# Layer 0 with its eight PSUM banks divided 4 / 2 / 2 in place of 3 / 2 / 3

## The chip, the cores and the metric

The kernel runs on one core of a Trainium2 chip. The metric is the device time of one execution in microseconds (us). A core has TensorE (PE, matmuls), VectorE (DVE), ScalarE (ACT), GpSimd (POOL) and SyncE (SP, which here only starts DMAs). Each engine takes its own instructions in the order in which they are written, and engines wait for each other with semaphores. PE writes only to PSUM: eight banks of 128 partitions x 512 fp32 values. A bank is filled by PE, read out by DVE or ACT, and may then be filled again.

## The reference, cut to what matters

Two layers over x of 8 batches x 256 tokens x 128 channels. The change concerns layer 0 alone, whose two halves share the input:

```
L0 attention (gated slot attention), 8 heads of 16 channels, 64 slots:
  q, k = silu(x Wq), silu(x Wk);  v = x Wv;  f = sigmoid(x Wf1 Wf2);  s = 1 - f
  scan 1: hk = hk * f + k s^T ;  ok = q hk ;  qv = softmax(ok)
  scan 2: hv = hv * f + s v^T ;  ov = qv hv
  out = rmsnorm_per_head(ov * sigmoid(x Wg1 Wg2)) * norm_w @ Wo
L0 experts: 16 routed (top 8) and 1 shared:
  y = sum_e mix[e] * ((silu(x Wg[e]) * (x Wu[e])) @ Wd[e])
x1 = x + attention * silu(y)                    (layer norm ahead of both halves)
layer 1 (encoder and local attention) reads x1
```

## The kernel before, in words

Layer 0 (`layer0`) computes everything in chunks of 8 tokens and groups of 64, so that both scans become matmuls and one short scan over chunks on DVE. Batches (256 tokens, two tiles of 128) go one after the other, and three streams of work are interleaved on the engines.

* **g, slot attention** (`slot_attention`). For each batch PE does, in this order: `x_t` (transposes x), `fg1`, `qk`, `kv`, `f0`/`f1`, `gate`, `mid0`, `mid1`, `decay`, `near`, `spread0`, `spread1`, then four `state` jobs in two halves each (L424; each fills one bank for the key state and one for the value state, and DVE scans both at L863), four `state_t` transposes (L437, of the key states), `slots0`, `slots1`, `w_t0`, `w_t1`, `q_t0`, `q_t1`.
* **r, read-out** (`read_out`). `near_v` (L495), `far0`, `far1` (L510), `read` (L524), `og_t` (L531), `attn` (L538) of a batch, after its `q_t`; DVE then writes x1, and SP stores it.
* **m, the experts** (`moe`). `route`, then `in0`, and for e = 1 to 16 the pair `in(e)`, `out(e-1)`, and last `out16`. `in(e)` (L551, L552) puts gate and up products into one bank. ACT takes a tanh of the gate half (L683), DVE multiplies twice (`hid(e)`, L951 and L953), which empties the bank. `out(e)` (L560) multiplies by the down weights into another bank, which ACT empties with the mixing weight (`weigh(e)`, L692); POOL adds it to y (L774).

Each stream owns a set of PSUM banks (`Banks`). Its jobs take the banks in turn: job n uses bank n mod (number of banks), and `wait_free` makes PE wait until the job that had the bank before has been emptied. A batch has 34 g jobs that take a bank, 9 r jobs and 35 m jobs (`route`, 17 in, 17 out).

The order in which an engine goes through its streams is written out by hand as a string, one letter for each step of a stream (`TURNS0`, walked by `turns`): `g`, `r`, `m`, and `n` for the layer norm of x, which is done two batches at a time. An engine never leaves this order: an instruction that waits holds up everything behind it on its engine. The first step of stream m on PE waits for the DMAs of all expert weights. SP's string orders the DMAs that spread k and v into chunks (`g`) and those that store x1 (`r`); one of these steps, that of batch 1, also loads the last quarter of x.

Layer 0 ends when SP's last store has landed; layer 1 begins after it.

Of the kernel before, what the change touches and what calls it, by code (L numbers as in the profile page):

```python
# [13 lines left out]
B = 8  # L14
# [187 lines left out]
def layer0(nc, x, x1, w, const, psum):  # L202

    NP, NQ = B // 2, 2 * NT
    ctx = ExitStack()
    with ctx:
        def sb(name, *shape):
            return ctx.enter_context(nc.sbuf_tensor(name, list(shape), F32))

        def sem(name):  # L210
            return ctx.enter_context(nc.semaphore(name))
# [32 lines left out]
        slots, slot_q = sb("slots", P, NT, HM), sb("slot_q", P, NT, HM)  # L244
# [27 lines left out]
        g_jobs = (["x_t", "fg1", "qk", "kv", "f0", "f1", "gate", "mid0", "mid1", "decay", "near0", "near1"]  # L272
                  + [f"spread{i}{a}" for i in range(2) for a in range(2)]
                  + [f"state{j}{r}" for j in range(NB) for r in range(2)]
                  + [f"state_t{g}" for g in range(NG)]
                  + ["slots0", "slots1", "w_t0", "w_t1", "q_t0", "q_t1"])
        r_jobs = ["near_v0", "near_v1", "far00", "far01", "far10", "far11", "read", "og_t", "attn"]
        m_jobs = ["route"]
        for e in range(E + 1):
            m_jobs += [f"in{e}"] + ([f"out{e - 1}"] if e else [])  # L280
        m_jobs += [f"out{E}"]
        G = Banks(ctx, nc, "slots", psum[0:3], [(b, j) for b in range(B) for j in g_jobs])
        R = Banks(ctx, nc, "read", psum[3:5], [(b, j) for b in range(B) for j in r_jobs])
        M = Banks(ctx, nc, "moe", psum[5:8], [(b, j) for b in range(B) for j in m_jobs])
        SN = {n: sem(f"n_{n}") for n in ("var", "rstd", "xn", "step")}
        SG = {n: sem(f"g_{n}") for n in ("qk_tanh", "k_tanh", "v_copied", "q_heads", "chunks0", "chunks1", "half0", "half1", "exp", "softplus", "tanh_f", "slot_w",
                                         "sub", "slot_exp", "slot_q", "den", "step")}
# [3 lines left out]
        with nc.Block() as block:  # L291
            @block.sync
            def _(sync):
# [8 lines left out]
                def slot_attention():  # L302
                    for b in range(B):
                        G.wait_emptied(sync, (b, "kv"))
                        if b:
                            G.wait_filled(sync, (b - 1, f"state{NB - 1}1"))
                        for chunk in range(CT):
# [21 lines left out]
            def _(pe):  # L329
                def slot_attention():  # L330
                    pe.wait_ge(loads, N_LOADS)
                    pe.wait_ge(wide_loads, N_FG)
                    for b in range(B):
                        h = xn_t[:, b % 2]
                        job = (b, "x_t")
                        G.wait_free(pe, job)
                        pe.wait_ge(SN["xn"], b // 2 + 1)
                        for t in range(NT):
                            last = pe.transpose(G.tile(job)[:, t * P:(t + 1) * P], xn[:, NT * (b % 2) + t, :], ident[:])
                        G.is_filled(last, job)  # L340
                        yield
                        G.wait_emptied(pe, job)
                        job = (b, "fg1")
# [136 lines left out]
                def read_out():  # L480
                    pe.wait_ge(scaled, 1)
                    for b in range(B):
# [4 lines left out]
                        for i in range(2):  # L487
                            R.wait_free(pe, (b, f"near_v{i}"))
                        for t in range(NT):
                            for j in range(NB):  # L490
                                for g in range(2):
                                    for i in range(2):
                                        rows, own = slice(GM * i, GM * (i + 1)), slice(GRP * g, GRP * (g + 1))
                                        at = (t * NB + j) * GRP
                                        last = pe.matmul(R.tile((b, f"near_v{i}"))[own, at:at + GRP], slot_w_t[rows, t, j, own], slot_q_t[rows, t, j, own],  # L495
                                                         start=True, stop=True)
                                        if t == NT - 1 and j == NB - 1 and g == 1:
                                            R.is_filled(last, (b, f"near_v{i}"))
                        yield
                        for j in range(NB):  # L500
                            G.wait_emptied(pe, (b, f"state{j}1"))
                        for t in range(NT):
                            for i in range(2):
                                R.wait_free(pe, (b, f"far{t}{i}"))
                            for j in range(NB):
                                for g in range(2):
                                    for i in range(2):
                                        rows, own = slice(GM * i, GM * (i + 1)), slice(GRP * g, GRP * (g + 1))
                                        n = 2 * t + g
                                        last = pe.matmul(R.tile((b, f"far{t}{i}"))[own, j * P:(j + 1) * P], slot_q_t[rows, t, j, own],  # L510
                                                         v_state[rows, j, n:GDK * NCH:NG], start=True, stop=True)
                                        if j == NB - 1 and g == 1:
                                            R.is_filled(last, (b, f"far{t}{i}"))
                            yield
# [27 lines left out]
                def moe():  # L542
                    pe.wait_ge(loads, N_LOADS)
                    pe.wait_ge(expert_loads, N_EXPERTS)
                    for b in range(B):
                        h = xn_t[:, b % 2]

                        def experts_in(e):
                            job = (b, f"in{e}")
                            M.wait_free(pe, job)  # L550
                            pe.matmul(M.tile(job)[:, 0:T], w_in_t[:, e, 0, :], h, start=True, stop=True)  # L551
                            M.is_filled(pe.matmul(M.tile(job)[:, T:2 * T], w_in_t[:, e, 1, :], h, start=True, stop=True), job)  # L552

                        def experts_out(e):
                            job = (b, f"out{e}")
                            M.wait_free(pe, job)
                            M.wait_emptied(pe, (b, f"in{e}"))
                            n = (E + 1) * b + e
                            for t in range(NT):
                                last = pe.matmul(M.tile(job)[:, t * D:(t + 1) * D], hid[:, n % 2, t * P:(t + 1) * P], w_down_t[:, e, :], start=True, stop=True)  # L560
                            M.is_filled(last, job)
# [423 lines left out]
def layer1(nc, x1, out, wa, wf, const, psum):  # L985
# [7 lines left out]
    with ctx:  # L993
# [808 lines left out]

TURNS0 = {
    "sync": (
        "ggrgrggrgrgrgrrr"),
    "tensor": (
        "ggggmmggmmmmgggmmggmgmmggmmmgmgmmmmggmmggmmggggggggmmmmgggrgggrmggrmmmrgggmmggmgrmrgmgmmggggggggggggggmmmmgggr"
        "gggmrggrmmmrgggmmggmmgmmgmgmmgmgmmmmgrgmmmmgrgmmmgggmgggggmmmmgmgggggrggrrgggmmgmrgmgmmgmgmmmggmmgmgmmmggmmggm"
        "mggmmgmmmgmmmggrmmgmggrmmgggmggrmrmmgggrmgmmgmmgmgmgmmmgrgmmmmggmmggmmggggmmgmmmgmmmggrmmgmggrmmgggmggrmrmmggg"
        "rmgmmgmmgmgmgmmmgrgmmmmggmmggmmggggmmgmmmgmmmggrmmgmggmmgggrmggrmmmrggmmgrmmgmrmmgmmmgmmgmgmmmggmmggmmmmggmmmm"  # L1810
        "ggmmgggmmgmmggmrgrgggggmmmmgmmmgmrmmmrgmgmmgrmmmgrmmmgmmmmgmmmmgmmgmrmmmgmgrggggmmggggmmgmmmgmmmggmmmmgmmgmmrm"
        "mmrmmrmmmrmmmmmmrr"),
    "scalar": (
        "ggggmmgmgggmmgggmmmmmmmmmmmmmmmmmmgggggmgggmgggmmgggmggggmmgggmmmmrmmmmggggmgmgggmgggmmgggmggggmmgggmmmmmmmmmm"
        "mmmmmrmmmmmmmgggmggmmggggggmmgmggggggmgggmmmmmmmmmmmmmmmmmmggmmggmmmmmgmmmgggmmgrmggmggmgmmggggmmmgggmmmmmmmmm"
        "mmmmmmmmmggggmmmmmgmmmgggmmgrmggmggmgmmggggmmmgggmmmmmmmmmmmmmmmmmmggggmmmmmgmmmgggmmgmggrmggmgmmggggmmgmmgmgm"
        "mmmmmmmmmmmmmmmmmmmmmmmggmmggmmgmmmgggrggggmggmmmmgmmmgmggmmmgmmmggmmmmmmmmmmmmmmmmmrmmmmmmmggggmmmmmgmmmggmmm"
        "gmmgmgmmmmmmmmmmmmmmmmrm"),
    "gpsimd": (
        "nnggmmmmmmmmmmmmgmgnmrmmmmmgmgmrmmmmmmmmmmmmmggnmmrmmmmmmmmmmmmmmmggmmmmmmmmmmmrmmmmmmggmmmmmmmmmmmrmmmmmmggmm"  # L1820
        "mmmmmmrmmmmmmmmmgmgmmmmmmmmmmmrmmmmmmmmmmmmmmmmmmmmrmm"),
    "vector": (
        "nnnggmmmmmmmgggggmggmmggmmggmggmggmmggggmgnrrmggrrnrrrrrmgggmggrmggrggrggmggmggmmmmggggmgmrrggrrrrrrrmgggmggmm"
        "ggrmggmmggmmggmmggmmgggggnrmrggrrmnrrmrmmmrrrgggrgmggmgmggmgmgmgmggmgmrmmgmgmgmgmggrgrmmmrrmmrrmrmrgggmggmggrm"
        "ggmmrggmggmggmmrmgmrgmgmgmgngrgrmmmrrmmrrmrmrgggmggmggrmggmmrggmggmggmmrmgmrgmgmgmggrgmrmmmmrrrmrrmrmgggmrmrgm"
        "ggmgmrgmggmgmgmgmgmgmrmggmgmgmgmmmggmrmrmmrrrrmrmmrgrrmggmmggrmmggmrmmggrmggmgmgmmggmmrmgmgmmgmgmgmmrrmrrrmrrm"
        "rmrmmrrr"),
}

TURNS1 = {  # L1830
# [33 lines left out]
def build(nc, x, w0, attn1, ffn1, tables0, tables1, x1, out):  # L1864
    with ExitStack() as ctx:
        psum = [ctx.enter_context(nc.psum_tensor(f"bank{i}", [P, 512], F32)) for i in range(8)]
        layer0(nc, x, x1, w0, tables0, psum)
        layer1(nc, x1, out, attn1, ffn1, tables1, psum)
# [62 lines left out]
```

## Time and profile before

| | us |
|---|---|
| median of 3 runs (lowest to highest) | 1294.76 (1294.68 to 1295.83) |
| the profiled execution | 1299.84 |
| its span on the core | 1297.7 |
| part of the span until layer 1's first DMA is issued | 547.5 |
| PE busy / DVE busy / ACT busy over the whole span | 1109.6 (86%) / 975.6 (75%) / 654.3 (50%) |

The profile lists for each engine how long it was busy, and for each idle stretch which engine released it. The granted clock (PEclk) is the share of full speed that TensorE's clock was given; it has two levels, 1.2 and 2.4 GHz, so that 0.50 is a stretch at the lower one.

### The profile page before, as it was taken

To read this page: it belongs to the slowest core of one execution; us is meant where nothing else is said; L and a number is where in the kernel's file an instruction comes from. 1 tells how busy PE (TensorE), PEld (TensorE's weight loads), DVE (VectorE), ACT (ScalarE), POOL (GpSimd) and SP (SyncE) were. 2 spreads that over 40 slices of the span, in tenths; PEclk is the share of its full clock that TensorE was granted. 3 is DMA by queue.
4 is the path that set the end of the run, shared out by engine and by line. 5 is a ranking of instruction groups with operands and counts; after the bars stand their busy time and mean duration, and the time that the engine had idled before them with its cause. 6 is when DMAs were issued, how large, how long until landed. Compare 5 with 4: busy or idle time off the path is not lost.

```text
span 1297.7 us, 26750 instructions
## 1 busy us (share of the span) xinstructions
PE 1109.6 (86%) x10208; PEld 824.0 (64%) x10224; DVE 975.6 (75%) x2240; ACT 654.3 (50%) x1244; POOL 508.0 (39%) x498
## 2 busy tenths in 40 slices
PE   3897998999999998628778998898999999988965
PEld 2676676877777777415556766576666675666653
DVE  2587787778778777557687977877878897879763
ACT  2562655566565664214445564655556546545422
POOL 3131323324233331354444744544364435445221
PEclk9898999999999998868899998999999999989998
DMA  5000000000000000170000000000000000000000
GB/s 162 7 10 6 10 2 21 2 14 4 13 6 9 6 9 6 33 279 4 8 11 9 12 11 11 11 12 3 9 11 12 1 11 11 9 19 20 9 21 17
DMA packets 24844, 27.32 MB, mean 21 GB/s; under 512 B 8416, under 2 KB 20080, under 8 KB 24208
## 3 DMA queue, kind: packets, MB, share of 16 engines
q1 hardware_dynamic: 24288, 24.84, 6.8%
q8 instruction: 83, 1.36, 0.5%
q10 hardware_dynamic: 432, 0.79, 0.2%
q14 instruction: 41, 0.34, 0.1%
HBM read 16.11 MB, written 2.10 MB: 14 GB/s over the span
## 4 chain that ended last, share of the span: by engine, by line
PE 28%; DVE 18%; ACT 4%; DMA 3%; issue 3%; SPq 1%; POOL 1%; POOLq 0%; DVEq 0%; ACTq 0%
PE bank L1257 4%; PE bank L1229 3%; PE bank L1221 2%; DMA l_s<-l_x 2%; DVE l_sq L1702 2%; PE bank L1267 2%; PE bank L1373 2%; PE bank L1381 1%; DVE sim_max L1728 1%; DVE l_sq L1708 1%; DVE sim L1734 1%; DVE norm L1698 1%; PE bank L1319 1%; DVE l_qk L1710 1%; DVE e_n L1094 1%
## 5 line engine op out<-in xcount | busy, mean ns | idle before, releaser
L774 POOL TENSOR_TENSOR y<-y,part 128x256 f32<-128x256 f32 x128 | 95.6, 747 | 253.8 <-ACT part L692 252.8
L1563 POOL TENSOR_TENSOR l_turned<-l_qk,l_rot 128x256 f32<-128x256 f32 x128 | 108.4, 878 | 98.2 <-ACT l_qk L1440 98.2
L692 ACT ACTIVATE part<-bank,mix 128x128 f32<-128x128 f32 x272 | 85.1, 367 | 89.8 <-PE bank L560 87.0
L1567 POOL TENSOR_TENSOR rnorm<-norm,half_pow 128x16 f32<-128x16 f32 x32 | 106.9, 3339 | 3.2 <-DVE norm L1699 2.2
L1257 PE MATMUL bank<-l_w,l_h 128*128 128x512 f32 x192 | 95.9, 623 | 12.5 <-DMA l_w<-L_ffn_w 7.8
L1546 POOL TENSOR_TENSOR e_rstd<-e_var,half_pow 128x4 f32<-128x4 f32 x32 | 36.3, 1133 | 164.9 <-DVE e_var L1090 164.8
L560 PE MATMUL bank<-w_down_t,hid 128*128 128x128 f32 x544 | 90.7, 291 | 9.7 <-DVE hid L953 8.3
L560 PEld LDWEIGHTS bank<-w_down_t,hid 128*128 128x128 f32 x544 | 77.1, 195 | 29.0 <-issue 16.4
L683 ACT ACTIVATE tanh_g<-bank 128x256 f32<-128x256 f32 x136 | 52.8, 388 | 77.8 <-PE bank L552 67.2
L551 PE MATMUL bank<-xn_t,w_in_t 128*128 128x256 f32 x272 | 86.6, 401 | 0.6 <-issue 0.6
L552 PE MATMUL bank<-xn_t,w_in_t 128*128 128x256 f32 x272 | 82.5, 385 | 0.0
L951 DVE SCALAR_TENSOR_TENSOR hid<-tanh_g,bank 128x256 f32<-128x256 f32 x136 | 56.1, 412 | 25.8 <-ACT tanh_g L683 24.6
L1473 ACT ACTIVATE sim_t<-bank 128x512 f32<-128x512 f32 x64 | 37.4, 596 | 62.9 <-PE bank L1306 62.6
L1221 PE MATMUL bank<-e_h,e_w 128*128 128x512 f32 x128 | 64.9, 620 | 2.5 <-ACT e_h L1420 2.0
L1257 PEld LDWEIGHTS bank<-l_w,l_h 128*128 128x128 f32 x192 | 33.8, 196 | 51.9 <-issue 20.4
L953 DVE TENSOR_TENSOR hid<-hid,bank 128x256 f32<-128x256 f32 x136 | 57.2, 421 | 4.7
L1267 PE MATMUL bank<-layer_tables,l_qk 128*128 128x128 f32 x256 | 37.9, 292 | 26.0 <-DVE l_qk L1710 25.5
L1698 DVE TENSOR_REDUCE norm<-l_sq 128x16 f32<-128x1024 f32 x32 | 38.9, 1215 | 27.6 <-ACT l_sq L1444 27.5
L552 PEld LDWEIGHTS bank<-xn_t,w_in_t 128*128 128x128 f32 x272 | 52.9, 194 | 7.5
L1440 ACT ACTIVATE l_qk<-bank 128x512 f32<-128x512 f32 x64 | 37.9, 598 | 33.4 <-PE bank L1257 33.2
L424 PE MATMUL bank<-kv_chunks,to_mid 64*64 64x128 f32 x1024 | 44.7, 290 | 9.7 <-DVE k_state L863 6.3
L1267 PEld LDWEIGHTS bank<-layer_tables,l_qk 128*128 128x128 f32 x256 | 31.3, 151 | 33.4 <-DVE l_qk L1710 30.8
(266 smaller groups left out, 2994.4 us busy)
## 6 DMA issues: line engine op xcount, KB each, us to landing
l_v<-l_v SPq DMA_DIRECT2D x32, 130.0 KB, 2.3
l_w<-L_ffn_w SPq DMA_DIRECT2D x2, 1557.0 KB, 12.4
e_w<-L_attn_w SPq DMA_DIRECT2D x2, 1536.0 KB, 8.7
w_in_t<-L_ffn_w_in SPq DMA_DIRECT2D x4, 512.0 KB, 5.6
kv_chunks<-kv SPq DMA_DIRECT2D x128, 16.0 KB
w_down_t<-L_ffn_w_down SPq DMA_DIRECT2D x4, 256.0 KB, 5.9
x<-attn SPq DMA_DIRECT2D x32, 32.0 KB
x_loc<-x SPq DMA_DIRECT2D x4, 256.0 KB, 6.2
```

The source lines that it names most:

```text
L551: pe.matmul(M.tile(job)[:, 0:T], w_in_t[:, e, 0, :], h, start=True, stop=True)
L552: M.is_filled(pe.matmul(M.tile(job)[:, T:2 * T], w_in_t[:, e, 1, :], h, start=True, stop=True), job)
L560: last = pe.matmul(M.tile(job)[:, t * D:(t + 1) * D], hid[:, n % 2, t * P:(t + 1) * P], w_down_t[:, e, :], start=True, stop=True)
L692: last = act.activation(part[:, n % 2, t, :], M.tile(job)[:, t * D:(t + 1) * D], ACT.Copy, scale=mix[:, p, t, e:e + 1])
L774: ins = pool.tensor_tensor(y[:, p], y[:, p], part[:, n % 2], ALU.add)
L951: dve.scalar_tensor_tensor(hid[:, n % 2, :], tanh_g[:, n % 2, :], 1.0, M.tile(job)[:, 0:T], ALU.add, ALU.mult).then_inc(SM["hid"], 1)
L953: M.is_emptied(dve.tensor_tensor(hid[:, n % 2, :], hid[:, n % 2, :], M.tile(job)[:, T:2 * T], ALU.mult), job)
L1221: bank.is_filled(pe.matmul(bank.tile(job)[:], w1[:, k * P:(k + 1) * P], e["h"][:], start=True, stop=True), job)
L1257: Lo.is_filled(pe.matmul(Lo.tile(job)[:], l_h[:, t * P:(t + 1) * P], l_w[:, lf, a * INNER:(a + 1) * INNER], start=True, stop=True), job)
L1267: last = pe.transpose(Lo.tile(job)[:, j * P:(j + 1) * P], src, ident[:])
L1563: last = pool.tensor_tensor(turned[:, t, hs, to], qk[:, t, hs, src], by, ALU.mult)
L1567: pool.tensor_tensor(rnorm[:, t, :], norm2[:, t, :], half_pow[:], ALU.pow).then_inc(SL["rnorm"], 1)
```

## The change

Slot attention gets four banks in place of three, the experts get two in place of three, and the read-out keeps two (others than before). The five strings of `TURNS0` are replaced by others. No instruction of any engine is added, removed or altered: each string has as many letters of each kind as before. Layer 1 is not touched.

```diff
-        G = Banks(ctx, nc, "slots", psum[0:3], [(b, j) for b in range(B) for j in g_jobs])
-        R = Banks(ctx, nc, "read", psum[3:5], [(b, j) for b in range(B) for j in r_jobs])
-        M = Banks(ctx, nc, "moe", psum[5:8], [(b, j) for b in range(B) for j in m_jobs])
+        G = Banks(ctx, nc, "slots", psum[0:4], [(b, j) for b in range(B) for j in g_jobs])
+        R = Banks(ctx, nc, "read", psum[4:6], [(b, j) for b in range(B) for j in r_jobs])
+        M = Banks(ctx, nc, "moe", psum[6:8], [(b, j) for b in range(B) for j in m_jobs])
...
     "sync": (
-        "ggrgrggrgrgrgrrr"),
+        "ggrgrgrgrggrgrrr"),
     "tensor": (
-        "ggggmmggmmmmgggmmggmgmmggmmmgmgmmmmggmmggmmggggggggmmmmgggrgggrmggrmmmrgggmmggmgrmrgmgmmggggggggggggggmmmmgggr"
...
+        "gmmmggggmmgmmmmmggmmggmmggmmggmmggmmggmmggmmggmmgggmmgmmggmmgggrmmggmmgmgmgrmrggmmggmmrggmmgggmmgmmggmmggmmmmg"
...
     "vector": (
-        "nnnggmmmmmmmgggggmggmmggmmggmggmggmmggggmgnrrmggrrnrrrrrmgggmggrmggrggrggmggmggmmmmggggmgmrrggrrrrrrrmgggmggmm"
...
+        "nnnmmmmmmggmmmmgggmgggmggmggmggmggmgmgmgmggmgnrmrngmgmmmmrrrmrrrmgggmggggmrmggmggmggmggmrrmgmgmggmrgmgmgmrrrrr"
...
```

Spelled out, PE's order in some places (the digit ahead of the point is the batch):

```
start, before:     g0.x_t fg1 qk kv | m0.route in0 | f01 gate | in1 out0 in2 out1 | mid0
start, after:      g0.x_t | m0.route in0 in1 | fg1 qk kv f01 | out0 in2 | gate | out1 in3 out2 in4 out3 | mid0
batch 1, before:   g1.state0a | m1.route | state0b | in0 in1 | state1a ... state3b, state_t0 to 3, slots0, slots1, w_t0, w_t1 | out0 in2
batch 1, after:    g1.state0a 0b 1a | in5 out4 | 1b | in6 out5 | 2a 2b | in7 out6 | 3a 3b | in8 out7 in9 out8 | state_t0 to 3 | in10 out9 | slots0
batch 4, after:    g4.state0a 0b | m3.out16 m4.route | 1a | in0 | 1b 2a | in1 | 2b | r3.read | 3a 3b | out0 in2 out1 | state_t0
batch 7, before:   g7.state0b | m6.out15 r6.og_t m6.out16 m7.route in0 | state1a | in1 | state1b | r6.attn | 2a 2b 3a 3b | out0 in2 | state_t0
batch 7, after:    g7.state0a | m6.in13 out12 | 0b | r6.far1 | in14 out13 | 1a 1b | in15 out14 | 2a 2b | in16 out15 | 3a 3b | out16 m7.route in0 | state_t0
end, before:       g7.q_t1 | out8 in10 | near_v | out9 in11 out10 | far0 | in12 out11 | far1 | in13 out12 in14 | read | out13 in15 out14 in16 out15 out16 | og_t attn
end, after:        g7.q_t1 | r6.attn | in6 out5 | near_v | in7 out6 | far0 | in8 out7 | far1 | in9 out8 | read | in10 out9 in11 out10 in12 out11 | og_t | in13 out12 | attn | in14 out13 in15 out14 in16 out15 out16
```

On DVE the end reads, after: near_w twice, `hid7`, far and its sum, `hid8`, far and its sum, `hid9`, read, `hid10`, `hid11`, og, `hid12` to `hid16`, silu, attn. The load of the last quarter of x is released by DVE's `attn` step of batch 1; from there to the statistics of that quarter DVE has, before, `qk`, `kv`, near_w twice and a routing step, and after, `den`, `hid12`, the normalising of two batches, `qk`, `hid13`, `kv`. On ACT, between the relu of `f0`/`f1` of batch 0 and the exp and ln that `mid0` waits for, there stand two tanh and three weigh steps of the experts, in place of one tanh.

## Rows read from the trace of the kernel before

**Rows 1.** Windows: stages from one `x_t` to the next, and after the last `q_t1`

```profile
core 0: us, PE busy (x) PEld busy (x) DVE busy (x) ACT busy (x) POOL busy (x), PEclk, DMA share, GB/s
78.51:133.28 54.77, 46.46 (x639) 35.84 (x640) 43.22 (x94) 25.79 (x55) 12.58 (x14) 0.91 0.04 9
133.28:190.67 57.39, 54.02 (x703) 42.39 (x704) 44.57 (x79) 33.51 (x78) 18.82 (x22) 1.00 0.03 7
314.20:375.67 61.47, 58.12 (x718) 46.45 (x719) 49.61 (x105) 35.82 (x84) 19.49 (x23) 0.97 0.04 8
441.45:517.75 76.30, 71.11 (x782) 56.80 (x782) 57.98 (x127) 43.59 (x110) 25.06 (x31) 0.96 0.04 9
517.75:543.30 25.55, 20.22 (x263) 16.12 (x262) 17.93 (x39) 9.65 (x29) 9.56 (x11) 0.96 0.01 2
```

**Rows 2.** Windows: four stretches of 10 us, same columns

```profile
110.00:120.00 10.00, 4.99 (x78) 3.67 (x71) 8.53 (x19) 0.07 (x1) 0.00 (x0) 0.72 0.05 13
120.00:130.00 10.00, 9.59 (x155) 8.99 (x156) 5.92 (x14) 3.51 (x8) 0.00 (x0) 0.77 0.01 3
200.00:210.00 10.00, 6.46 (x56) 4.93 (x57) 8.85 (x26) 6.70 (x10) 1.04 (x1) 0.83 0.14 26
490.00:500.00 10.00, 7.28 (x77) 5.67 (x78) 9.12 (x23) 1.40 (x4) 0.40 (x1) 0.66 0.00 0
```

**Rows 3.** Waits of PE from 30 to 547 us: total, times, longest

```profile
PE bank L560 <- DVE hid L953: 8.3, 17, 1.6
PE bank L424 <- DVE k_state L863: 6.3, 5, 1.5
...
PE bank L510 <- DVE near_w L897: 4.1, 3, 1.7
...
PE bank L404 <- DVE qk_near L840: 3.0, 3, 1.0
```

**Rows 4.** Waits from 194 to 206 us, all engines

```profile
DVE stats L791 <- DMA x_all<-L_attn_x: 3.2, 1, 3.2
```

**Rows 5.** Groups by line in layer 0: busy us, mean ns, idle before

```profile
L863 DVE TENSOR_TENSOR_SCAN k_state<-bank,chunk_decay 128x512 f32<-128x512 f32 x32 | 39.1, 1221 | 9.0 <-PE bank L424 9.0
```

**Rows 6.** Timeline of the start: start us, duration us, engine, line

```profile
16.42 0.43 SPq L300 DMA_DIRECT2D w_down_t<-L_ffn_w_down  x1
...
20.66 0.69 PE L345 MATMUL bank<-xn_t,w_fg 128*64 128x256 f32 x1 [1.82 <-ACT xn_t L595]
...
25.28 0.66 PE L567 MATMUL bank<-gate_t,xn_t 128*128 128x16 f32 x4
...
34.84 2.83 PE L374 MATMUL bank<-softplus,tables 128*128 128x512 f32 x4 [2.27 <-ACT softplus L630]
```

**Rows 7.** DMA issues: KB each, median us from issue to landing

```profile
w_down_t<-L_ffn_w_down SPq DMA_DIRECT2D x1, 64.0 KB, 6.7
```

**Rows 8.** Timeline of the end of layer 0

```profile
522.87 2.03 PE L510 MATMUL bank<-v_state,slot_q_t 64*64 64x128 f32 x32
...
529.33 0.61 PE L560 MATMUL bank<-w_down_t,hid 128*128 128x128 f32 x4
...
529.78 0.60 PE L551 MATMUL bank<-xn_t,w_in_t 128*128 128x256 f32 x2
...
530.21 0.59 PE L552 MATMUL bank<-xn_t,w_in_t 128*128 128x256 f32 x2
...
534.57 0.60 PE L551 MATMUL bank<-xn_t,w_in_t 128*128 128x256 f32 x2
...
537.07 0.68 PE L560 MATMUL bank<-w_down_t,hid 128*128 128x128 f32 x4 [0.55 <-DVE hid L953]
...
542.85 0.42 DVE L935 SCALAR_TENSOR_TENSOR attn<-attn,x_all 128x256 f32<-128x256 f32 x1
...
547.52 0.34 SPq L1100 DMA_DIRECT2D layer_tables<-tables  x1
```

More of the change, by code:

```diff
@@ L1804 @@
     "sync": (
-        "ggrgrggrgrgrgrrr"),
+        "ggrgrgrgrggrgrrr"),
     "tensor": (
-        "ggggmmggmmmmgggmmggmgmmggmmmgmgmmmmggmmggmmggggggggmmmmgggrgggrmggrmmmrgggmmggmgrmrgmgmmggggggggggggggmmmmgggr"
-        "gggmrggrmmmrgggmmggmmgmmgmgmmgmgmmmmgrgmmmmgrgmmmgggmgggggmmmmgmgggggrggrrgggmmgmrgmgmmgmgmmmggmmgmgmmmggmmggm"
-        "mggmmgmmmgmmmggrmmgmggrmmgggmggrmrmmgggrmgmmgmmgmgmgmmmgrgmmmmggmmggmmggggmmgmmmgmmmggrmmgmggrmmgggmggrmrmmggg"
-        "rmgmmgmmgmgmgmmmgrgmmmmggmmggmmggggmmgmmmgmmmggrmmgmggmmgggrmggrmmmrggmmgrmmgmrmmgmmmgmmgmgmmmggmmggmmmmggmmmm"
@@ L1811 @@
-        "ggmmgggmmgmmggmrgrgggggmmmmgmmmgmrmmmrgmgmmgrmmmgrmmmgmmmmgmmmmgmmgmrmmmgmgrggggmmggggmmgmmmgmmmggmmmmgmmgmmrm"
-        "mmrmmrmmmrmmmmmmrr"),
-    "scalar": (
[L1814 to L1818, printed above, removed]
+        "gmmmggggmmgmmmmmggmmggmmggmmggmmggmmggmmggmmggmmgggmmgmmggmmgggrmmggmmgmgmgrmrggmmggmmrggmmgggmmgmmggmmggmmmmg"
@@ new lines @@
+        "gggmmgmmgmmggrmmgrggmmggmmggmmgrmmrgmggmgrgmmmgggmmggmmggmmggmmggmmgggmmrgmmggmmgrmmggrmmggmmggmmgrmmrggmmggmm"
+        "rgmgmgrgggmmmggmmggmmmmggggmmggmmggmmgrmmggrmmggmmggmmgrmmrggmmggmmrggmmggmmgmggmgrggmmmggmmgggmmgmmggmmgrmmgg"
+        "rmmggmmggmmgrmmrggmmggmmrggmmggmmggmmggmmgmgmggggggmmgmgrmmgmmgggmmggmmgmmgrmmmmggmmrggmmrggmmrgmmgggmmrmmrmmg"
+        "gmmgmgmggggggmmgmgmmgmmggggmmggmmgrmmmmggmmggmmrrgmmgmmrgmmgrmmggmmggmmggmmmggmgggrgmmgmgmmmmgrmmgrmmrmmrmmrmm"
+        "rmmmmmmrmmrmmmmmmm"),
@@ new lines @@
+    "scalar": (
+        "gmmggmggmmgmgmmgmmgmmggmmmmmmmmmmmmggmmggmmgmmgggmmgggmmggmgmmmggggmmgmmggmmmmmmmmmmmmmmggggmmmmgmmgggrmmgggmm"
+        "ggmmggmmgggmgmmmggmmmmmmmmmmmmggmmggmmgmmgggmmgrmmggmmggmmggmmgggmmgmmggmmmmmmmmmmmmmmggggmmgmmgggmmgrmmggmmgg"
+        "mmggmmgggmmgmmggmmmmmmmmmmmmggmmggmmmgmgggmmgrmmggmmggmmggmmgggmmgmmggmmmmmmmmmmmmggggmmgmmgggmmgmmgggmmggmmgm"
+        "mggmmgmmrgmmggmmmmmmmmmmmmmmmmggggmmgmmgggmmgmmggggmmggmmggmmgmmgmmrggmmmmmmmmmmmmmmmmmmggggmmmgmmmgggmmgrmmgm"
+        "mmmmmmmmmmmmmrmmmmmmmmmm"),
@@ L1819 @@
     "gpsimd": (
-        "nnggmmmmmmmmmmmmgmgnmrmmmmmgmgmrmmmmmmmmmmmmmggnmmrmmmmmmmmmmmmmmmggmmmmmmmmmmmrmmmmmmggmmmmmmmmmmmrmmmmmmggmm"
-        "mmmmmmrmmmmmmmmmgmgmmmmmmmmmmmrmmmmmmmmmmmmmmmmmmmmrmm"),
+        "nngmgmmmmmmmmmmmmmmmmnggmmmmrmmmmmmmmmmgmgmmmmmmmmmmrmmmmgmgmnmmmmmmmmmrmmmmgmgmmmmmmmmmrmmmmmgmgmmmmmmmmmmmmr"
+        "mgmgmmmmmmmmmmmmmmmrmggmmmmmmmmmmmmmmrmmmmmmmrmmmmmmmm"),
     "vector": (
-        "nnnggmmmmmmmgggggmggmmggmmggmggmggmmggggmgnrrmggrrnrrrrrmgggmggrmggrggrggmggmggmmmmggggmgmrrggrrrrrrrmgggmggmm"
@@ L1824 @@
[L1824 to L1827, printed above, removed]
+        "nnnmmmmmmggmmmmgggmgggmggmggmggmggmgmgmgmggmgnrmrngmgmmmmrrrmrrrmgggmggggmrmggmggmggmggmrrmgmgmggmrgmgmgmrrrrr"
@@ L1828 @@
+        "mmgmgmmmgggmgggmggmggmggmgrmrrgmrgmgrmgrmrgmngmgnmrrrrmrmgggrggmgmgmrmmmggmggmggmggmrrmggmgrmgrmrgmgmgmrrrrmrm"
+        "gggmgggmgggrmgmgmgmmmggmgrmrrmggmgrmgrmrgmngmgmrrrrmrmgggmgggmggmggmgggmgmgmrmmmggmgrmgrmrmgggmrrmmmrmgggmrgrg"
+        "mgrgmrrmrgmggmgggmgmgmrmmmggmgrmgrmggmrgrmmmmgrgmgrgmrggmrgrmrgmggmggmgggmrmrmrmmmgrmgmgrmgrmrgmrrmrrrmrrrmrmm"
+        "rmmmmmrr"),
 }
```

## The prediction

> **What bounds the kernel now.** I read the windows first, cut at each batch's `x_t` on PE, to see whether PE or DVE sets the pace; then the granted clock in them; then PE's waits; then the timeline at both ends. Layer 1 is untouched, and its first DMA is issued at 547.52 [rows 8], so only those 547.5 us of the span are in play.
>
> In layer 0 PE sets the pace. In a steady batch it is busy 58.12 of 61.47 us, DVE 49.61 [rows 1]. The reader should see two kinds of loss in the windows. One is idle PE: 517.75 to 543.30 has 5.3 us of it, the stage of batch 1 (78.51 to 133.28) 8.3. The other is the clock, which falls to its lower level behind a stall: it averages 0.91 in the stage of batch 1, 0.97 in the steady one, 1.00 in 133.28 to 190.67, the stage with the least idle time for its work [rows 1]. A stall thus costs itself and half of the busy time that PE then spends at 1.2 GHz. Since the change moves only order and banks, its worth is the stalls that it takes out, less those that it puts in.
>
> **What it removes.** With three banks, `state` job j+1 needs the bank of the key state of job j, so PE waits for that scan (1.22 us [rows 5]); with four it needs only the scans of job j-1. That wait is 6.3 us in 5 places [rows 3]. It hurts where no expert work stands between the states. Batch 1 has such a run, and 110 to 120 shows it: PE busy 4.99 of 10, DVE 8.53. The clock is 0.72 there and 0.77 in the next 10 us [rows 2]. Idle time is 5.0; the lower clock I price at 1.1 in the first window (about half of the 2.8 that 0.28 x 10 would be, since PE idles meanwhile) and 2.3 (0.23 x 10) in the second: 8.4 together. The new order has five expert pairs in that run. Batch 7's run, 490 to 500: idle 2.7, clock 0.66, 0.34 x 10 = 3.4 less a fourth for idle time, 2.6: 5.3 together [rows 2]. It too gets expert pairs.
>
> In 200 to 210 PE is idle for 3.5 us and the clock 0.83, 1.7 more [rows 2], 5.2 together; with it goes some 1 us of idle just before. The cause is not a bank: DVE waits 3.2 us for the last load of x [rows 4], and far and hid steps are queued behind it. In the new order two hid steps and the normalising step stand between the step that releases this load and the statistics, which gives the load its time, so I count 6.
>
> `far` follows `near_v` on PE with at most one expert product between, and waits up to 1.7 us for the eviction, 4.1 in 3 places [rows 3], each followed by a clock of 0.97 over a batch (0.03 x 61.5 = 1.8 [rows 1]). In the new order an expert pair or more stands between: 4.1 + 2 x 1.8 = 7.7. `spread0` waits for a bank that `near` holds, 3.0 [rows 3]; with four banks it doesn't. And 0.9 of the 6.3 is outside the two runs. In all 8.4 + 5.3 + 6 + 7.7 + 3.0 + 0.9 = 31 us.
>
> **What it adds at the start.** `route`, `in0` and `in1` now stand ahead of `fg1`, and `route` waits for all expert weights. The last of these DMAs is issued at 16.42 and lands 6.7 later [rows 6, 7], at 23.1, where `fg1` began at 20.66 [rows 6]. So PE idles 2.4 us more; the three jobs then take about 2.6 (`route` 0.66 [rows 6], two in at 0.87 [rows 8], and gaps), which is only moved. The softplus of batch 0 has two weigh and one tanh step more ahead of it on ACT, and `mid0`, at 34.84 before after a wait of 2.3 [rows 6], should begin near 40; PE fills that with two more experts. Net +3, between 0 (if the experts fill it all) and +6 (if the clock falls a second time).
>
> **What it adds at the end.** With two banks a job shares its bank with the job two before, so `in(e)` waits until `hid(e-1)` has emptied the bank, where with three it waited for `out(e-3)`. A bare expert is then a chain: from `in16` at 534.57 to `out16`, which waits for `hid16`, at 537.07 [rows 8]: 2.5 us, against 0.87 + 0.45 = 1.3 of PE work (out at 529.33, in at 529.78, its second half at 530.21 [rows 8]). After the last `q_t1` the old order has 7 in-jobs left, the new one 11. Counting from there: `attn` of batch 6 and the wait for `hid5` 1.2; the cadence with `near_v` 2.5; two with a far of 2.03 [rows 8] 3.5 each; one with read 3.6; one with DVE's five read steps ahead of `hid10` 3.2; five bare ones 12.5; then `hid16`, `out16`, weigh, y, tanh, silu and the two last DVE steps 6.5. That makes 36.5, against 517.75 to the last DVE step's end, 542.85 + 0.42 [rows 8], 25.5. Of the 11.0 more, 4 in, 3 out and one `attn` (3.5 + 1.4 + 1.0 = 5.9) are work done earlier before. Net +5, from 2 (if the last pairs are hidden) to 9 (if PE, busy a little over half of this stretch, falls to 1.2 GHz).
>
> **What it adds in between.** The same rule of two banks holds for all 136 experts: `in(e)` and `out(e-1)` now both wait for `hid(e-1)`, in DVE's queue. Three banks let `in(e)` run ahead; the waits on hid were 8.3 us in 17 places [rows 3], 0.06 an expert. In a batch an expert has 61.47 / 17 = 3.6 us, over the 2.5 of the chain, so the wait is short unless DVE is late. DVE in its turn is 81% busy, and a scan of 1.22 can stand ahead of a hid. Batch 4 shows the tightest place: from `state0a` to `state_t0` DVE has 8 scans, far, four routing steps and three hid, about 16 us with 9.8 of scans, where PE has about 13. Bounds for the extra wait: nothing, and 55 us, one scan ahead of every third hid (1.22 x 136 / 3). I take 0.1 us an expert, 14 us, near the 0.06 that a row shows; the cover is g or r work of 1 us or more between two pairs, which stands in most places.
>
> The row for this is 0.06 us an expert with three banks [rows 3]. The Trainium skill, Perfetto Trace Analysis, section Identifying Performance Opportunities, says that the same gap repeating on the engine that should be saturated can mean that PSUM is too small for the next tile. By that rule a bank taken from the experts, the most frequent jobs, returns as a gap at each of them; that is the slower case below. The trace so far bears it out only for the states, where 5 waits repeat.
>
> The read-out keeps two banks and POOL the same work; I cost both at nothing, since POOL is idle for more than half of a batch.
>
> **Sum.** -31 + 3 + 5 + 14 = -9, and 1 more since stalls taken out let the batches behind them start at the full clock: -10. The profiled execution of 1299.84 would become 1289.8; it stands 5.1 above the median shown, so the predicted median is 1294.76 - 10 = 1284.8.
>
> **Rivals.**
> (a) The coupling of experts and DVE costs more. It decides at (31 - 8) / 136 = 0.17 us an expert; at 0.25 it is 34 us, and the time 1294.8 - 31 + 8 + 34 = 1306. For it: DVE at 81%, in strict order. Against it: 3.6 us an expert for a chain of 2.5.
> (b) The stalls go, but DVE is late in other places in their stead (scans and routing steps coincide in batches 3 to 6), and the sum is about nothing: 1294.8. For it: 85% busy DVE in 110 to 120 while PE was idle. Against it: the stage 133.28 to 190.67 ran at a full clock with interleaved states.
> (c) The coupling is free and both ends cost half: -31 + 4 = -27, 1268. For it: most pairs have g work between. Against it: the plain chain at the end can't be hidden.
> That the change doesn't do what it says is excluded: banks and orders are in the code.
>
> **How the numbers follow.** Forecast 0.52 (its own range 1273 to 1291), (a) 0.24, (b) 0.12, (c) 0.12. This kernel's measurement can tell about 0.2%, 2.6 us, from no change. Faster is the forecast and (c), with a little of (b): 0.65; same 0.12; slower 0.23. The range of 8 in 10 leaves out half of (c) and half of (a): 1270 to 1304.
>
> **What would show it.** Right: in 100 to 130 no stretch with PE half idle beside busy scans; the waits of L424 for k_state and of L404 for qk_near under 2 us together; no wait of DVE for x; mean clock near 0.98 in the middle. `fg1` near 26 and `mid0` near 40. After the last `q_t1`, some 36 us, with PE waiting for hid at nearly every expert. Layer 1's first DMA near 537. Wrong: waits on hid over 30 us in all, or batches longer than 61 us at the same PE work.

## The result, and the profile after

After the change the kernel takes 1303.39 us (median of 7 runs, 1301.16 to 1304.47) where before took 1295.83 in the same session (7 runs, 1294.01 to 1299.96): a ratio of 1.0052, 95% interval [1.0038, 1.0067]. That is some 7 us slower; the forecast was 10 us faster.

The execution of before that stands ahead of the prediction (1299.84) had more time at the low clock than most; a second profile of the same kernel, 1293.89, lies nearer the median of 1295.8, and "before" below means that one unless the first is named. In it layer 1's first DMA is issued at 541.22, in after at 548.09, so the 7 us lie in layer 0.

After, windows cut as in [rows 1] (us, then busy us of PE, PEld, DVE, ACT, POOL with instructions, granted clock, DMA share, GB/s): three stages from one `x_t` to the next (batches 0, 1 and 5), the end, the whole of layer 0, and the four stretches of [rows 2].

```profile
18.28:79.43 61.15, 50.70 (x506) 39.80 (x509) 38.30 (x85) 34.06 (x78) 14.91 (x21) 1.00 0.10 31
79.43:138.87 59.44, 54.45 (x703) 44.17 (x704) 48.44 (x109) 34.09 (x80) 18.69 (x23) 1.00 0.03 6
316.83:373.62 56.79, 53.47 (x692) 42.55 (x693) 45.08 (x93) 32.37 (x76) 14.23 (x19) 1.00 0.04 9
507.65:543.84 36.19, 26.04 (x294) 21.31 (x293) 21.29 (x47) 13.11 (x39) 12.31 (x14) 0.98 0.02 5
18.28:543.84 525.56, 467.42 (x5728) 374.19 (x5744) 401.76 (x847) 287.04 (x681) 155.92 (x187) 1.00 0.05 11
110.00:120.00 10.00, 8.50 (x117) 6.56 (x108) 9.08 (x15) 3.02 (x9) 5.07 (x4) 1.00 0.01 2
120.00:130.00 10.00, 8.90 (x107) 8.23 (x108) 7.09 (x13) 4.97 (x13) 2.18 (x3) 1.00 0.01 2
200.00:210.00 10.00, 9.83 (x124) 7.60 (x126) 7.86 (x25) 8.23 (x17) 6.98 (x9) 1.00 0.21 48
490.00:500.00 10.00, 9.53 (x217) 8.91 (x218) 9.32 (x24) 3.47 (x9) 0.40 (x1) 1.00 0.01 3
```

Before (the second profile), the start, the stage of batch 1, the end, and the whole of layer 0:

```profile
18.29:73.98 55.69, 47.58 (x488) 36.01 (x489) 36.21 (x79) 30.67 (x67) 12.66 (x17) 1.00 0.10 33
73.98:128.21 54.23, 46.35 (x640) 35.23 (x639) 43.22 (x94) 25.76 (x55) 12.55 (x14) 0.91 0.05 9
511.51:536.97 25.46, 20.15 (x263) 16.11 (x262) 17.93 (x39) 9.63 (x29) 9.54 (x11) 0.96 0.01 2
18.29:536.97 518.68, 470.88 (x5744) 368.71 (x5744) 399.57 (x847) 287.60 (x681) 156.85 (x187) 0.98 0.05 11
```

The whole of layer 0 is the line to read first, but its two forms are not yet comparable: 5728 matmuls in after, 5744 in before, though both kernels run the same ones. The trace of after lacks the 16 matmuls of L462, two in each batch; only their weight loads are in it. Before (second profile), then after:

```profile
L462 PE MATMUL bank<-no_bias x16: 389/390/391, 65.8 to 503.0; 128*128 128x512 bf16 x16
```

```profile
L462 PEld LDWEIGHTS bank<-no_bias x16: 95/96/96, 69.7 to 496.9; 128*128 128x128 bf16 x16
```

In after there are also, from 30 to 547 us, 16 short idle gaps of PE on "issue" (the profile shows nothing that it waited for); the second profile of before has none:

```profile
PE bank L551 <- issue: 1.4, 9, 0.2
PE bank L454 <- issue: 0.8, 3, 0.3
PE bank L560 <- issue: 0.5, 3, 0.2
PE bank L524 <- issue: 0.3, 1, 0.3
```

These 3.0 us are the missing matmuls, so they are busy time (the first profile of before lacks the same 16). With them PE's busy time went from 470.9 to 470.4 us and its idle time from 47.8 to 55.1: the 6.9 us are idle time. The stalls that the prediction aimed at are gone: where [rows 2] show a clock of 0.72, 0.77, 0.83 and 0.66 there now stands 1.00 in all four, and PE is busy 8.5 to 9.8 us of 10. The waits say what came instead. PE's waits from 30 to 547 us in after (us, times, longest), to be laid beside [rows 3]:

```profile
PE bank L551 <- DVE hid L953: 25.0, 39, 1.4
PE bank L374 <- ACT softplus L630: 5.5, 3, 2.2
PE bank L424 <- PE bank L424: 4.9, 24, 0.2
PE bank L560 <- DVE hid L953: 2.5, 2, 1.5
PE bank L437 <- DVE k_state L863: 2.4, 4, 0.7
...
PE bank L424 <- DVE v_state L863: 1.5, 2, 0.8
...
PE bank L510 <- DVE far L905: 0.9, 1, 0.9
```

And in before (second profile):

```profile
PE bank L560 <- DVE hid L953: 8.2, 17, 1.2
PE bank L424 <- DVE k_state L863: 6.3, 5, 1.5
PE bank L510 <- DVE far L905: 4.9, 2, 4.5
PE bank L510 <- DVE near_w L897: 4.1, 3, 1.7
PE bank L476 <- DVE slot_q L876: 3.5, 8, 0.9
...
PE bank L404 <- DVE qk_near L840: 3.0, 3, 1.0
...
PE bank L374 <- ACT softplus L630: 2.3, 1, 2.3
```

`in` jobs (L551) now wait for the hid step of the expert before, 39 times and never longer than 1.4 us: the bank that they need is the one that this step empties. The end of layer 0 shows the bare chain (PE, ACT and DVE lines picked from the timeline; start us, us):

```profile
537.21 0.70 PE L551 MATMUL bank<-xn_t,w_in_t 128*128 128x256 f32 x2 [0.94 <-DVE hid L953]
...
538.38 0.38 ACT L683 ACTIVATE tanh_g<-bank 128x256 f32<-128x256 f32 x1 [1.44 <-PE bank L552]
538.79 0.42 DVE L951 SCALAR_TENSOR_TENSOR hid<-tanh_g,bank 128x256 f32<-128x256 f32 x1 [1.64 <-PE bank L560]
...
539.25 0.42 DVE L953 TENSOR_TENSOR hid<-hid,bank 128x256 f32<-128x256 f32 x1
...
539.82 0.68 PE L560 MATMUL bank<-w_down_t,hid 128*128 128x128 f32 x4 [1.03 <-DVE hid L953]
```

From 537.21 to 539.82 is 2.6 us for an expert with 1.3 us of work on PE.

### The profile page after: what moved, and what is told of

The parts are those of the page before. It is cut to its first block, busy times and chain, and to the rows that moved or that the text cites. A ratio compares the mean times of both kernels' runs of the same rounds, so it can differ in the third digit from the quotient of the medians.

```text
span 1299.4 us, 26759 instructions
## 1 busy us (share of the span) xinstructions
PE 1102.0 (85%) x10208; PEld 824.1 (63%) x10224; DVE 978.6 (75%) x2240; ACT 652.5 (50%) x1244; POOL 506.9 (39%) x498
## 4 chain that ended last, share of the span: by engine, by line
PE 27%; DVE 18%; ACT 4%; DMA 3%; issue 3%; SPq 1%; POOL 1%; POOLq 0%; DVEq 0%; ACTq 0%
PE bank L1257 4%; PE bank L1229 3%; PE bank L1221 2%; DMA l_s<-l_x 2%; DVE l_sq L1702 2%; PE bank L1267 2%; PE bank L1373 2%; PE bank L1381 1%; DVE l_sq L1708 1%; DVE sim_max L1728 1%; DVE sim L1734 1%; DVE norm L1698 1%; PE bank L1319 1%; DVE l_qk L1710 1%; DVE e_n L1094 1%
## 5 line engine op out<-in xcount | busy, mean ns | idle before, releaser
L551 PE MATMUL bank<-xn_t,w_in_t 128*128 128x256 f32 x272 | 93.4, 425 | 27.1 <-DVE hid L953 25.0
L951 DVE SCALAR_TENSOR_TENSOR hid<-tanh_g,bank 128x256 f32<-128x256 f32 x136 | 56.6, 416 | 57.5 <-ACT tanh_g L683 34.4
L560 PEld LDWEIGHTS bank<-w_down_t,hid 128*128 128x128 f32 x544 | 81.2, 192 | 12.4 <-DVE hid L953 3.7
L560 PE MATMUL bank<-w_down_t,hid 128*128 128x128 f32 x544 | 84.5, 278 | 3.0 <-DVE hid L953 2.5
L552 PE MATMUL bank<-xn_t,w_in_t 128*128 128x256 f32 x272 | 81.9, 383 | 0.0
L551 PEld LDWEIGHTS bank<-xn_t,w_in_t 128*128 128x128 f32 x272 | 42.7, 191 | 58.6 <-DVE hid L953 41.2
L552 PEld LDWEIGHTS bank<-xn_t,w_in_t 128*128 128x128 f32 x272 | 52.5, 193 | 7.4
```

Source lines behind the costliest of these rows:

```text
L951: dve.scalar_tensor_tensor(hid[:, n % 2, :], tanh_g[:, n % 2, :], 1.0, M.tile(job)[:, 0:T], ALU.add, ALU.mult).then_inc(SM["hid"], 1)
```

## The experiments

Times are medians; each ratio is against before, run beside the kernel on the same chip (1295.42 for the first four, 1295.77 for the next three, 1295.56 for the last three).

**Before, again.** No edit.

> The kernel before, once more, for a second profiled execution. In the first pair of traces layer 1's first DMA is issued at 547.5 us before and 548.1 after, 0.6 apart, while the medians are 7.6 apart; the profiled execution of before took 1299.84, the median of its other runs 1295. Theory A (the prediction was made from an execution that lost more to stalls and the lower clock than most, so that the gain of taking them out was sized too high): this trace shows layer 1's first DMA near 543, and a mean clock in layer 0 above the 0.96 of the first trace. Rival B (layer 0 is the same in each execution, and the change makes layer 1 longer): again 547, and the difference between the medians lies behind it.

Ratio 1.0 [0.9983, 1.0017], 1296.65 us (12 runs, 1293.89 to 1300.33). Its profile put layer 1's first DMA at 541.22 instead of 547.52, while layer 1 itself took the same (750.2 and 750.5; after 751.3). Theory A holds, and the change must be read against this profile. By the first one layer 0 seemed unchanged, and the whole loss would have had no place.

**The new orders with the old banks.**

```diff
-        G = Banks(ctx, nc, "slots", psum[0:4], ...
-        R = Banks(ctx, nc, "read", psum[4:6], ...
-        M = Banks(ctx, nc, "moe", psum[6:8], ...
+        G = Banks(ctx, nc, "slots", psum[0:3], ...
+        R = Banks(ctx, nc, "read", psum[3:5], ...
+        M = Banks(ctx, nc, "moe", psum[5:8], ...
 (and four turns of PE moved forward, so that three banks suffice)
```

> The new five orders on the old banks, 3/2/3; four steps of PE's order are moved forward (three by two places or less), which three banks for slot attention need. Theory A1 (the two banks of the experts cost the gain): PE's waits for hid fall from 27.5 us to 8 to 14, the state waits for k_state come back with 3 to 6 us, and the time is 1288 to 1295. Rival A2 (the new orders themselves are worse, at both ends above all, and the banks matter little): 1300 to 1306, with waits for hid still over 20 us and the stretch after the last q_t1 still 36 us.

1329.47 us, ratio 1.0247 [1.0221, 1.0273]; neither theory. With the third expert bank back, PE's waits of L560 for hid are 4.7 us, but the states need the fourth slot bank:

```profile
PE bank L424 <- DVE k_state L863: 19.7, 14, 2.6
```

That is 23 us of waits for hid less and 20 us for the states more. It does not explain why the layer is 28 us longer than in after (553.36 against 525.56): the waits for softplus are 8.6 instead of 5.5, others grew as well, and PE is busy 486.24 us, 16 longer, at a granted clock of 0.97.

**The old orders with the new banks.** The same three lines the other way round in before, and seven turns of PE moved.

> The old five orders on the new banks, 4/2/2; seven steps of PE's order are moved forward by one place, which two banks for the experts need. Theory A1: an order that runs the in-jobs ahead pays for the lost third bank at most experts: waits for hid from 8 to 35 us or more, 1310 to 1325. Rival A2: within 5 us of before, 1291 to 1300.

1431.44 us, ratio 1.1037 [1.101, 1.1064], far beyond both ends. The old orders let `in` jobs run ahead, which two banks do not allow:

```profile
PE bank L551 <- DVE hid L953: 91.9, 56, 3.5
```

PE's busy time rose too, by 51 us (521.86, at a granted clock of 0.91).

From these two: neither half of the change stands alone. In after the new orders hide all but 25.0 of the 91.9.

**After with the old start.** `route`, `in0` and `in1` go behind `fg1`, `qk` and `kv` again (the first turns of PE, ACT and DVE):

```diff
-    "tensor": "gmmmgggg...
+    "tensor": "ggggmmmg...
```

> The changed kernel with the first eight steps of PE and ACT and the first eleven of DVE put as in the old orders: fg1, qk, kv ahead of route, in0, in1. If the wait of route for the expert weights (4.5 us in the trace of after) costs at the end of layer 0 what it costs there, 2 to 4 us less than the changed kernel: 1299.5 to 1301.5. Rival: the experts fill the time behind it, within 1 us of the changed kernel.

1302.35 us, ratio 1.0045 [1.003, 1.006], 1 us under after: the rival holds. `x_t` of batch 1 came at 79.50 (after: 79.43). The 4.5 us that `route` waits for expert weights thus cost nothing that the old start would save: in its stead PE waits there 1.8 us for the transposed input and 1.5 more for hid, and is busy 1 us longer.

**One pool of banks, new orders.** The three streams' banks become one pool; a string lists, in the order in which PE fills them, which bank each job takes: the one emptied longest ago in after's trace.

```diff
-        G = Banks(ctx, nc, "slots", psum[0:4], [...])
-        R = Banks(ctx, nc, "read", psum[4:6], [...])
-        M = Banks(ctx, nc, "moe", psum[6:8], [...])
+        pool = Pool(ctx, nc, psum, BANKS0)
+        G = PoolBanks(pool, "slots", [...])
+        R = PoolBanks(pool, "read", [...])
+        M = PoolBanks(pool, "moe", [...])
```

> The new orders as they are, but the eight banks are one pool: each job, in the order in which TensorE fills them, is given the bank that was emptied longest ago in the trace of after. No expert's in-job then has to take the bank of the in-job before it. Theory C (the coupling of experts to hid is the price of the change): the 25.0 us of waits for hid on line 551 fall under 5; a part comes back on line 560, where each out-job still needs its own hid; layer 1's first DMA comes 12 to 20 us earlier than 548, and the kernel takes 1283 to 1291. Rival D (VectorE and ScalarE set the pace of the experts, the bank only shows it): line 560 takes over what line 551 loses, TensorE's idle time in layer 0 stays near 58, and the kernel takes 1299 to 1305.

1287.34 us (1286.32 to 1288.32), ratio 0.9928 [0.9905, 0.9951]: 16 us faster than after and faster than before as well. Its lines stand 22 lower (L573 is L551, L582 is L560, L396 is L374). Layer 0's window and waits of PE from 18 to 545 us:

```profile
18.20:530.21 512.01, 469.83 (x5744) 373.26 (x5744) 397.41 (x847) 285.69 (x681) 156.13 (x187) 0.98 0.05 11
```

```profile
PE bank L396 <- ACT softplus L652: 10.5, 7, 3.8
PE bank L582 <- DVE hid L975: 8.3, 12, 1.5
```

Theory C holds: the waits of `in` jobs are gone, 8.3 remain at `out` jobs, which need their own hid. PE's idle time is 42.2, 13 under after's 55.1, and its busy time about the same (469.8 and 470.4); the layer is 13.6 us shorter between these two traces, 16 us by the medians. A part did turn up elsewhere: the wait for softplus grew from 5.5 to 10.5.

**One pool of banks, old orders.** The same edit in before, with a string of banks of its own; no turn is moved.

> The old orders as they are, with the same pool of eight banks in place of three, two and three; nothing is moved. It takes the state, far and slot waits out of the old orders (k_state 6.3, far 4.9, slot_q 3.5, out-jobs' hid 8.2 in the typical execution of before) so far as they are waits for a bank. Theory E (the forecast's: a removed stall also gives back clock, 11.3 us on 20.2 of idle): some 13 us of idle go and 7 of busy time with them, about 1275. Theory F (what the traces of after showed: the removed idle is nearly all, busy time changes by under 4): 1282 to 1287. Rival G (these waits are for the data, or for an engine that is late, and not for a bank): 1291 to 1297.

1291.63 us, ratio 0.9955 [0.9939, 0.9971], in the range of rival G. Its waits of PE:

```profile
PE bank L582 <- DVE hid L975: 18.7, 22, 4.1
...
PE bank L459 <- DVE k_state L885: 5.0, 1, 5.0
PE bank L396 <- ACT softplus L652: 4.8, 2, 2.5
```

The waits for k_state at L424 (6.3), far (4.9), near_w (4.1) and qk_near (3.0) in before, 18.3 in all, are gone from the list; hid rose from 8.2 to 18.7, softplus from 2.3 to 4.8, and k_state came back at the transposes. PE's idle time fell from 47.8 to 44.9 (515.11 us with 470.26 busy). So of 18 us of removed stalls, 3 were gained in the trace (4 by the medians): the rest came back further on. These waits did go with the banks, so rival G's cause does not hold for them; that engines that were late stood behind them is argued from where they returned. Busy time went from 470.88 to 470.26 and the granted clock stayed at 0.98, so theory E, the clock that comes along with it, is out.

**Six banks for the last experts.** After, where the last 23 expert jobs, behind slot attention's last one, take the experts' two banks and slot attention's four in turn.

```diff
-  every expert job n: bank 6 + n % 2
+  the same, but from (batch 7, job 19) on: the one of banks 0-3, 6, 7 emptied longest ago
```

> After with one change: the last 23 jobs of the experts, those that TensorE reaches once slot attention's last job is filled, take six banks in turn (their own two and slot attention's four, which nobody else uses any more) in place of two. Theory C: the 5.6 us of waits for hid in the last 36.2 us go, the stretch falls to 30 to 33, and the kernel is 3 to 6 us faster than after: 1297 to 1300. Rival D: the out-jobs wait for their own hid instead, the stretch stays over 34.5, and the kernel takes 1301.5 to 1304.

1296.67 us (12 runs), ratio 1.0012 [0.9995, 1.003], just under theory C's range. The stretch behind the last `q_t1` fell from 36.19 to 31.21:

```profile
508.92:540.13 31.21, 24.77 (x295) 20.60 (x293) 21.34 (x47) 13.25 (x39) 12.34 (x14) 0.96 0.02 6
```

Theory C held here too: 5 us of the window. The time fell by 5 by the ratios, by 6.7 by the medians. In the pool's trace this stretch takes 30.98, 5.2 of its 13.6 us; the other 8.4 were gained ahead of it.

**Softplus left out, in three kernels.** In before, after and the pool with the new orders. Softplus is not computed, and everything behind it gets other numbers; ACT loads no second table.

```diff
-                        act.activation(sp[:], sp[:], ACT.Ln, bias=1.0).then_inc(SG["softplus"], 1)
+                        act.activation(sp[:], sp[:], ACT.Tanh, bias=1.0).then_inc(SG["softplus"], 1)
```

Before:

> Before with Ln replaced by Tanh: softplus is then not computed, and ScalarE loads no other table for it and back, 2 x 1.28 us a batch less; all else is as it was. It is the baseline for the next two. Theory H (the new waits of the new orders, for softplus and behind it, come from ScalarE's row of Exp, table load, Ln, table load): before has 2.3 us of waits for softplus, so it gains 2 to 5: 1290 to 1294. Rival I (ScalarE's block is not what PE waits behind; VectorE is): under 2 us, 1294 to 1296.

After:

> After with the same: softplus is not computed. Theory H: the 5.5 us of waits for softplus go, and some of those for hid with them: 6 to 10 us faster than after, 1293 to 1297, that is 3 us or more beyond what before gains. Rival I: it gains what before gains, 0 to 4: 1299 to 1303.

The pool:

> The new orders with the pool of eight banks and Ln replaced by Tanh (softplus not computed). Theory H: the 10.5 us of waits for softplus that came up there fall under 3, and the kernel takes 1275 to 1280. Rival I: the waits turn up at hid or at state instead, 1284 to 1288.

Ratios 0.9973 [0.9963, 0.9984], 0.9979 [0.9969, 0.9989] and 0.9871 [0.9857, 0.9884]; medians 1292.52, 1292.99 and 1278.89. So before gains 3 us, after 10 and the pool 8. Theory H holds in all three times (after is 0.01 under its range), with one miss: in the pool 5.2 of the 10.5 us of waits for softplus stayed, not under 3. Layer 0 without softplus, before, then after:

```profile
18.35:537.27 518.92, 472.37 (x5744) 371.16 (x5744) 398.60 (x847) 267.31 (x665) 156.85 (x187) 0.97 0.05 11
18.46:535.71 517.25, 468.32 (x5744) 373.75 (x5744) 401.51 (x847) 266.57 (x665) 156.01 (x187) 1.00 0.05 11
```

PE's idle time is 46.6 us in before, 1.2 less than with softplus, and 48.9 in after, 6.2 less. In after the waits for softplus went from 5.5 to 1.6 and those of L551 for hid from 25.0 to 21.8.

What the two tables do is seen on ACT in the pool (timeline; ACT and PE lines picked):

```profile
380.22 1.15 ACT L650 ACTIVATE softplus<-softplus,floor 128x1024 f32<-128x1024 f32 x1
381.39 1.28 ACT L652 ACT_TABLE_LOAD   x1
382.68 1.06 ACT L652 ACTIVATE softplus<-softplus 128x1024 f32<-128x1024 f32 x1
383.75 1.28 ACT L705 ACT_TABLE_LOAD   x1
...
383.79 3.78 PE L396 MATMUL bank<-softplus,tables 128*128 128x512 f32 x4 [3.75 <-ACT softplus L652]
...
385.05 0.38 ACT L705 ACTIVATE tanh_g<-bank 128x256 f32<-128x256 f32 x1
...
385.47 0.42 DVE L973 SCALAR_TENSOR_TENSOR hid<-tanh_g,bank 128x256 f32<-128x256 f32 x1 [6.26 <-ACT tanh_g L705]
```

For 4.8 us ACT serves no expert. PE waits 3.75 for softplus, DVE 6.26 for the tanh. Taken out everywhere, the change itself is worth nothing (1292.99 against 1292.52). With both the block and the shared pair of banks taken out, the new orders are 13.6 us ahead of the old ones with theirs (1278.89 against 1292.52). Some of that is the pool's, which gave the old orders 4 us by itself; the old orders with the pool and without softplus were not run.

## Why the prediction was wrong

Each term against the windows of before and after; the middle is what lies between `x_t` of batch 1 and the last `q_t1`.

- **Start, +3: right.** The stretch to `x_t` of batch 1 is 5.5 longer, 3.4 of it more busy time (two missing matmuls counted), which is moved work: +2.0. `route` waits 4.5 for the weights, `fg1` began at 27.51 and `mid0` at 39.98, where 26 and 40 were said.
- **End, +5: right.** 36.19 us against the 36.5 that were counted, 25.46 before: 10.7, of it 5.9 moved work, so +4.8. The count by expert, 2.5 us for a bare one, held, and six banks took 5 us of the stretch away.
- **Coupling to hid, +14: right.** PE's waits for hid in the middle rose from 5.0 to 18.2, by 13.2; the pool, which removes the cause, gave back 16 with the end's share in it and with what the other streams' banks are worth. Rival (a), which needed 0.17 us for each of 136 experts, is out: 16 / 136 is 0.12.
- **Removed stalls, -31 and -1: this step failed.** It had 20.2 us of idle time and 11.3 of clock in it.
  - The stalls did go: waits for k_state, far, near_w, slot_q, qk_near and spread fell in the middle from 22.5 to 4.9, by 17.6.
  - The clock did rise, in the very windows that the prediction named, but PE's busy time fell by 0.5 us instead of 12.3. (Against the first profile, which the prediction read, it fell by 6.9, from 474.31 to 467.42, both without the 16 matmuls; some 4 of that lie in batch 0, 51.47 there against 47.58 in the second profile, where the prediction counted nothing.) For 3.6 of the 12.3 the source was a steady stage at 0.97, which in the second profile (309.23 to 369.47) ran at 1.00. The rest is not because a low clock costs little here: in the new orders with the old banks, 16 us of busy time went with 0.03 x 553 = 17 us of lost clock. So what the full clock saved was probably spent at other matmuls. One place is L551, now 39 times behind a wait: its 272 matmuls took 425 ns on average where they took 396, 8 us in sum, some of it beside other matmuls. How much that explains, no run settles.
  - Some 5 us of new idle time were in no term. PE's idle time in the middle rose by 0.4 (34.4 to 34.8, with 2.7 us of missing matmuls taken off), where +13.2 - 17.6 would be -4.4. They are waits for softplus, +3.8, and swaps between the halves of the states (L424 behind L424), +1.3. Leaving softplus out takes 6.2 us of idle time from after and 1.2 from before, which are 5 apart: ACT's block of 4.8 us, which the prediction named only at the start of batch 0, stands in PE's way more often in the new order. That this is so because the new order puts the state, the `mid` and the experts' work closer together is argued, not shown.

Added up against -10: 11.8 of clock, 4.8 of new waits, 2.6 of stalls that stayed, less 2.0 at the coupling and the ends, is 17, and -10 + 17 is the +7 measured. Most signs of being right came true: the four windows, no waits of L424 for k_state or of L404, the 36 us at the end. The sum did not: layer 1's first DMA came at 548.09 where 537 was said. That 1303.4 lies inside 1270 to 1304 is luck: that range reached so far only because it took in half of rival (a).

The prediction also read one row wrongly on its way to the price of a stall. The stage 133.28 to 190.67, at a clock of 1.00, is not the one with the least idle time for its work: it idles 3.4 of 57.4 us, and the steady stage, at 0.97, 3.4 of 61.5 [rows 1].

Rival (b), other waits in the stalls' stead and a sum of nothing, came nearest in its mechanism, yet with ACT and not DVE as the late engine; in time (a)'s 1306 is nearer. The old orders with the pool show the same by themselves: 18 us of stalls out, 3 gained.

The rule of the Trainium skill (Perfetto Trace Analysis, section Identifying Performance Opportunities: the same gap repeating on the engine that should be saturated may mean too little PSUM) agrees with the trace: 39 gaps of at most 1.4 us at L551 are what the taken bank became. But the eight banks were enough; the fixed division of them was not. Not settled is how much of the pool's 16 us is hid alone, since it also frees the slot and read-out banks.

## What to carry to other kernels

A stall that is taken out of a static order is not yet a gain: price the wait that is late next on every engine of the chain, here a table switch on ACT, and do not count a lost clock as won before the busy time of a run shows it: here the clock went to 1.00 and busy time fell by 0.5 us of 12.3. When a scarce buffer is divided between streams, choose each job's buffer by when it was last emptied; here that gave 16 us with the same eight banks and the new orders, 4 with the old. And profile the baseline twice before stalls of a few us are put down to its code, and compare how many instructions two profiles hold before their busy times: 16 missing matmuls looked like 3 us of clock won.

## What was not expected of the hardware

The same kernel ran its first batch at two clocks. The first profile of before, then the second, from 36 to 48 us:

```profile
36.00:42.00 6.00, 6.00 (x21) 4.78 (x21) 2.23 (x4) 3.98 (x9) 0.00 (x0) 0.50 0.08 14
42.00:48.00 6.00, 5.05 (x40) 3.01 (x40) 1.77 (x5) 2.30 (x8) 1.45 (x2) 0.66 0.00 0
```

```profile
36.00:42.00 6.00, 5.05 (x46) 3.79 (x45) 3.15 (x7) 5.99 (x15) 0.47 (x1) 1.00 0.08 14
42.00:48.00 6.00, 5.62 (x72) 3.64 (x76) 5.20 (x12) 1.62 (x5) 1.72 (x3) 1.00 0.01 4
```

Behind the same wait for softplus the first has 61 matmuls in 12 us at a granted clock of 0.50 and 0.66, the second 118 at 1.00; there L380 took 392 ns on average where the second has 271, L374 1037 instead of 592. That single fall put `x_t` of batch 1 at 78.51 instead of 73.98, 4.5 of the 6.3 us by which the two differ in layer 0. So the low clock (1.2 GHz) cost nearly its full share (0.50 x 6 + 0.34 x 6 = 5.0 us) where a run of 128x512 and 128x32 matmuls stood on the path. Why the clock fell there in one execution and not in the other, no run shows.
